# Two conditional layers on one core: unrolled groups of two pairs in place of a loop over turns of four

**Profile.** One profiled execution on the slowest core, in us unless ns is written; L12 is line 12 of the kernel. 1 busy time (PEld: TensorE's weight loads), 2 busy tenths in 40 slices (PEclk: granted clock), 3 DMA queues, 4 the chain that ended last, 5 costly groups with the idle time before them and its releaser, 6 DMA issues.

```text
span 58.7 us, 1400 instructions
## 1 busy us (share of the span) xinstructions
PE 54.5 (93%) x389; PEld 30.9 (53%) x389; DVE 28.4 (48%) x65; ACT 29.6 (50%) x62; POOL 15.1 (26%) x29
## 2 busy tenths in 40 slices
PE   2999999999999999999999999999999999999910
PEld 2756567488855545446454554446544446554600
DVE  1034119999966553225545633335752225555520
ACT  5505543758759932269960031999302279940000
POOL 3775000000036810025424000544220045404000
PEclk9999999999999999999999999999999999999998
DMA  0599999999999798973789999979899992002222
GB/s 0 163 379 360 293 367 336 376 387 383 381 385 368 244 242 185 336 247 87 225 197 329 292 321 344 315 193 306 247 325 353 328 359 87 9 0 89 89 89 89
DMA packets 15591, 14.82 MB, mean 253 GB/s; under 512 B 1178, under 2 KB 15586, under 8 KB 15586
## 3 DMA queue, kind: packets, MB, share of 16 engines
q1 hardware_dynamic: 15360, 14.68, 76.9%
q10 hardware_dynamic: 194, 0.08, 0.5%
q0 software_dynamic: 32, 0.00, 0.0%
HBM read 12.67 MB, written 2.10 MB: 252 GB/s over the span
## 4 chain that ended last, share of the span: by engine, by line
PE 77%; DMA 7%; ACTq 5%; ACT 3%; issue 1%; DVE 1%; DVEq 0%
PE ps_prod L481 27%; PE ps_prod L459 24%; PE ps_x1T L467 9%; DMA bias_tables<-in_L_cond_bias 7%; PE ps_xT L448 6%; PE ps_x1T L431 2%; ACTq L271 2%; PE ps_prod L431 2%; ACT L250 1%; PE ps_prod L436 1%; ACT w_ring L282 1%; PE ps_xT L436 1%; PE ps_prod L519 1%; PE ps_prod L521 1%; ACTq L253 1%
## 5 line engine op out<-in xcount | busy, mean ns | idle before, releaser
L241 POOL TENSOR_TENSOR x_bias_ring<-x_ring,bias_rows 128x256 f32<-128x256 f32 x16 | 11.7, 730 | 36.7 <-DVE x_ring L335 24.4
L282 ACT ACTIVATE w_ring<-w_T 128x512 f32 x32 | 17.7, 620 | 3.5 <-issue 2.7
L459 PE MATMUL ps_prod<-w_ring,xT_ring 128*64 128x256 f32 x128 | 17.2, 389 | 0.3 <-ACT xT_ring L261 0.2
L481 PE MATMUL ps_prod<-w_ring,x1T_ring 128*64 128x256 f32 x128 | 17.1, 391 | 0.0
L261 ACT ACTIVATE xT_ring<-ps_xT 128x256 f32<-128x256 f32 x16 | 6.0, 377 | 14.7 <-PE ps_xT L448 14.6
L355 DVE TENSOR_TENSOR out_ring<-ps_prod,x_bias_ring 128x256 f32<-128x256 f32 x16 | 6.8, 425 | 10.5 <-PE ps_prod L481 10.5
L335 DVE TENSOR_TENSOR x_ring<-ps_prod,x_ring 128x256 f32<-128x256 f32 x16 | 6.8, 423 | 9.9 <-PE ps_prod L459 9.9
L459 PEld LDWEIGHTS ps_prod<-w_ring,xT_ring 128*64 128x64 f32 x128 | 8.2, 136 | 5.4 <-issue 2.4
L481 PEld LDWEIGHTS ps_prod<-w_ring,x1T_ring 128*64 128x64 f32 x128 | 7.9, 136 | 4.9 <-issue 2.3
L448 PE MATMUL ps_xT<-identity,x_ring 128*128 128x128 f32 x32 | 7.3, 328 | 0.0
L467 PE MATMUL ps_x1T<-identity,x_ring 128*128 128x128 f32 x32 | 7.0, 301 | 0.0
(11 more groups left out here) (44 smaller groups left out, 25.0 us busy)
## 6 DMA issues: line engine op xcount, KB each, us to landing
w_ring<-in_L_cond_weight SPq DMA_DIRECT2D x32, 256.0 KB, 4.3
out<-out_ring SPq DMA_DIRECT2D x16, 128.0 KB, 3.7
w_nat<-in_L_cond_weight SPq DMA_DIRECT2D x2, 768.0 KB, 6.0
x_ring<-in_x SPq DMA_DIRECT2D x12, 128.0 KB, 3.7
x_ring<-in_x SPq DMA_DIRECT2D x1, 512.0 KB, 3.4
w_nat<-in_L_cond_weight SPq DMA_DIRECT2D x1, 512.0 KB, 7.6
bias_tables<-in_L_cond_bias ACTq DMA_DIRECT2D x1, 64.0 KB
cat_row<-in_itok_B ACTq DMA_DIRECT2D x1, 0.1 KB
```

The source lines that it names most:

```text
L241: nc.gpsimd.tensor_tensor(x1_bias_ring[:, u, :], x1_ring[:, u, :], bias_rows[:, bass.ds(QUAD * turn + u, 1)].rearrange("p j d -> p (j d)") ...
L282: last = nc.scalar.activation(w1_ring[:, u, h].rearrange("p k o -> p (k o)"), w1_T[:, bass.ds(subs[2 * u + h], 1)].rearrange("p a k o -> p ...
L459: last = nc.tensor.matmul(ps_prod0[u % 2][half, 0:D], xT_ring[:, u, k, half], w0_ring[:, u, h, k, :], start=(k == 0), stop=(k == K - 1))
L481: last = nc.tensor.matmul(ps_prod1[u % 2][half, 0:D], x1T_ring[:, u, k, half], w1_ring[:, u, h, k, :], start=(k == 0), stop=(k == K - 1))
```

**Timings so far.**

| | before |
|---|---|
| time, median of 3 runs | 60.09 us |
| span of the profiled execution | 58.7 us |
| PE (TensorE matmul) busy | 54.5 us, 93% |
| DVE busy | 28.4 us, 48% |
| ACT busy | 29.6 us, 50% |
| POOL busy | 15.1 us, 26% |
| bytes moved by DMA, mean rate | 14.82 MB, 253 GB/s |
| DMA packets under 2 KB | 15586 of 15591 |

**Task.**

```python
# x (32, 64, 256) f32; category ids in 2..61, subject ids in 0..7, one of each per batch
# W0 (64, 256, 256), b0 (64, 256); W1 (8, 256, 256), b1 (8, 256), all f32
def reference(x, cat, sub, W0, b0, W1, b1):
    x = x + jnp.einsum('bli,bio->blo', x, W0[cat]) + b0[cat][:, None, :]
    x = x + jnp.einsum('bnh,boh->bno', x, W1[sub]) + b1[sub][:, None, :]
    return x
```

**Change tried.** The loops are unrolled and the pairs go in groups of two ("duos"). All of W0's picked matrices, all of x and the whole output get buffers of their own, so that no load waits for a buffer. x of a duo is transposed by four transposes, then written back by one copy of 128x512; the same for x1, so that 8 transposes of one duo stand together. The identity is added to W1^T as it is copied out of PSUM (by VectorE alone), which brings in the residual x1 of the second layer. b1 is added by one bf16 matmul per pair that starts the accumulation of the second product: its operand b1_parts holds b1 cut in three bf16 parts, and sub_select holds the one-hot of the subjects. GpSimd's addition falls away, and the last operation of VectorE is a copy. The input dimension is split as (p k) in place of (k p), so that a partition's weights are one run of 2 KB in memory; the transposes read with a stride of two elements. The warm-up has 12 matmuls in place of 15.

```diff
-    w0_rows = w0.rearrange("c (k p) o -> c p k o", p=P)
-    w1_rows = w1.rearrange("s (k p) h -> p s k h", p=P)
+    w0_rows = w0.rearrange("c (p k) o -> c p k o", k=K)
+    w1_rows = w1.rearrange("s (p m) h -> p s m h", m=K)
...
+        w0_all = sbuf("w0_all", [P, B, K, D])
+        x_all = sbuf("x_all", [P, PAIRS, D])
+        out_all = sbuf("out_all", [P, PAIRS, D])
+        ps_xT = psum("ps_xT")
+        ps_x1T = psum("ps_x1T")
+        ps_prod0 = [psum(f"ps_prod0{i}") for i in range(2)]
+        ps_prod1 = [psum(f"ps_prod1{i}") for i in range(4)]
...
         def _(sp):
+            load_x(0)
             load_w1(0)
+            load_w1(1)
             sp.wait_ge(cat_loaded, 16)
-            with sp.Fori(1, TURNS) as turn:
-                cats = categories(turn)
-                for u in range(QUAD):
-                    sp.wait_ge(x1_ready, QUAD * turn + u + 1 - QUAD)
-                    load_x(turn, u)
-                    load_w0(u, cats)
-                store_turn(turn - 1)
-            store_turn(TURNS - 1)
+            cats = categories(0)
+            load_w0(0, cats)
+            load_w0(1, cats)
+            load_x(1)
+            load_w1(2)
+            load_w1(3)
+            load_w0(2, cats)
+            load_w0(3, cats)
+            load_x(2)
+            for quad in range(1, 4):
+                cats = categories(quad)
+                for pair in range(4 * quad, 4 * quad + 4):
+                    load_w0(pair, cats)
+                    if pair % 2 and pair // 2 + 1 < DUOS:
+                        load_x(pair // 2 + 1)
+            for j in range(DUOS - 1):
+                store(2 * j, 2 * j + 2)
+            store(PAIRS - 2, PAIRS - 1)
+            store(PAIRS - 1, PAIRS)
...
         def _(pool):
+            nc.gpsimd.memset(b1_left[:, :], 0.0).then_inc(b1_zeroed, 1)
...
+            pool.wait_ge(b1_zeroed, 1)
+            for part in range(PARTS):
+                pool.dma_start(b1_left[part * GROUP:part * GROUP + S, :], b1).then_inc(b1_loaded, 16)
...
         def _(act):
+            copy_xT(0)
             act.wait_ge(sub_loaded, 16)
+            subs = subjects(0)
+            copy_xT(1)
+            act.wait_ge(w1_ready, S)
+            for j in range(DUOS):
+                if j % 2 == 0 and j:
+                    subs = subjects(j // 2)
+                pick_w1(2 * j, subs)
+                pick_w1(2 * j + 1, subs)
+                if j + 2 < DUOS:
+                    copy_xT(j + 2)
...
         def _(dve):
+            def copy_w1T(s):
+                dve.wait_ge(w1_filled, s + 1)
+                nc.vector.tensor_tensor(
+                    w1_T[:, s].rearrange("p k (o m) -> p k m o", m=K),
+                    ps_prod1[s % 4][:, :].rearrange("p (k m o) -> p k m o", k=K, m=K),
+                    eye[:, :, :].rearrange("p (k m) o -> p k m o", k=K), ALU.add).then_inc(w1_ready, 1)
...
+            def copy_out(pair):
+                dve.wait_ge(prod1_done, pair + 1)
+                nc.vector.tensor_copy(out_all[:, pair, :], ps_prod1[pair % 4][:, 0:D]
+                                      ).then_inc(out_ready, 1)
...
+            dve.wait_ge(eye_ready, 2)
+            for s in range(4):
+                copy_w1T(s)
...
+            nc.vector.tensor_scalar(cat_hot[:, :], cat_bcast[:, :], cat_index[:, 0:1], None,
+                                    ALU.is_equal).then_inc(cat_hot_ready, 1)
+            dve.wait_ge(sub_bcast_loaded, 16)
+            nc.vector.tensor_scalar(sub_hot[:, :], sub_bcast[:, :], sub_index[:, 0:1], None,
+                                    ALU.is_equal).then_inc(sub_hot_ready, 1)
+            dve.wait_ge(b1_loaded, 16 * PARTS)
+            nc.vector.tensor_copy(b1_parts[:, :], b1_left[:, :]).then_inc(b1_cut, 1)
+            for part in range(1, PARTS):
+                start = part * GROUP
+                for at in range(start, PARTS * GROUP, GROUP):
+                    dve.wait_ge(b1_cut, 1 if part == 1 else PARTS)
+                    nc.vector.tensor_tensor(b1_left[at:at + GROUP, :], b1_left[at:at + GROUP, :],
+                                            b1_parts[at:at + GROUP, :], ALU.subtract).then_inc(b1_rest, 1)
+                for i, at in enumerate(range(start, PARTS * GROUP, GROUP)):
+                    dve.wait_ge(b1_rest, 2 if part == 1 else PARTS)
+                    nc.vector.tensor_copy(b1_parts[at:at + GROUP, :], b1_left[at:at + GROUP, :]
+                                          ).then_inc(b1_cut, 1)
+            dve.wait_ge(sub_hot_ready, 1)
+            nc.vector.tensor_copy(sub_select[:, :, :],
+                                  sub_hot[:, :].unsqueeze(2).to_broadcast([PARTS * GROUP, B, L])
                                   ).then_inc(select_ready, 1)
+            dve.wait_ge(b0_gathered, 1)
+            nc.vector.tensor_copy(b0_cols[:, :, :], ps_b0).then_inc(b0_ready, 1)
+
+            add_x(0)
+            add_x(1)
+            for s in range(4, S):
+                copy_w1T(s)
             dve.wait_ge(b0_ready, 1)
+            copy_x1T(0)
+            for j in range(1, DUOS):
+                add_x(2 * j)
+                add_x(2 * j + 1)
+                copy_out(2 * j - 2)
+                copy_out(2 * j - 1)
+                copy_x1T(j)
+            copy_out(PAIRS - 2)
+            copy_out(PAIRS - 1)
...
         def _(pe):
+            def transpose_x1(j):
+                pe.wait_ge(x1_ready, 2 * j + 2)
                 for k in range(K):
+                    for u in range(2):
+                        col = (2 * k + u) * P
+                        last = nc.tensor.transpose(ps_x1T[:, col:col + P],
+                                                   x1_ring[:, (2 * j + u) % 4, k:D:K], identity)
+                last.then_inc(x1T_filled, 1)
+
+            def start_with_b1(pair):
+                if pair >= 4:
+                    pe.wait_ge(out_ready, pair - 3)
+                nc.tensor.matmul(ps_prod1[pair % 4][:, 0:D],
+                                 sub_select[:, 2 * pair:2 * pair + 2, :].rearrange("r b l -> r (b l)"),
+                                 b1_parts[:, :], start=True, stop=False)
...
+            transpose_x(0)
+            for s in range(4):
+                transpose_w1(s)
+            pe.wait_ge(cat_hot_ready, 1)
             for k in range(K):
+                last = nc.tensor.matmul(ps_b0[:, k, :], b0_table[:, k:D:K], cat_hot[:, :],
+                                        start=True, stop=True)
+            last.then_inc(b0_gathered, 1)
+            multiply_w0(0)
+            multiply_w0(1)
+            transpose_x(1)
+            for s in range(4, S):
+                transpose_w1(s)
+            pe.wait_ge(b1_cut, 4)
+            pe.wait_ge(select_ready, 1)
+            pe.wait_ge(w1_ready, S)
+            pe.wait_ge(b0_ready, 1)
+            for j in range(DUOS):
+                transpose_x1(j)
+                if j + 2 < DUOS:
+                    transpose_x(j + 2)
+                start_with_b1(2 * j)
+                start_with_b1(2 * j + 1)
+                if j + 1 < DUOS:
+                    multiply_w0(2 * j + 2)
+                    multiply_w0(2 * j + 3)
+                multiply_w1(2 * j)
+                multiply_w1(2 * j + 1)
```

More of the change, by code:

```diff
@@ L82, in two_conditional_layers @@
         w1_nat = sbuf("w1_nat", [P, S, K, D])
         w1_T = sbuf("w1_T", [P, S, K, D])
[L84 to L93, removed]
@@ L94, in two_conditional_layers @@
-        ps_prod0 = [psum(f"ps_prod0{i}") for i in range(2)]
[L95 to L101, removed]
+        w1_ring = sbuf("w1_ring", [P, 8, K, D])
+        x_all = sbuf("x_all", [P, PAIRS, D])
+        out_all = sbuf("out_all", [P, PAIRS, D])
@@ new lines, in two_conditional_layers @@
+        x_loaded = [sem(f"x_loaded{j}") for j in range(DUOS)]
+        w0_loaded = [sem(f"w0_loaded{j}") for j in range(PAIRS)]
+        w1_loaded = [sem(f"w1_loaded{i}") for i in range(S // 2)]
+        out_stored = sem("out_stored")
+        warm_zeroed = sem("warm_zeroed")
+        eye_zeroed = sem("eye_zeroed")
+        eye_ready = sem("eye_ready")
+        b1_zeroed = sem("b1_zeroed")
+        index_ready = sem("index_ready")
+        cat_hot_ready = sem("cat_hot_ready")
+        sub_hot_ready = sem("sub_hot_ready")
@@ L140, in two_conditional_layers @@
         block = ctx.enter_context(nc.Block())
[L144 to L153, removed]
@@ L155, in _, with load_x @@
         @block.sync
         def _(sp):
[L157 to L166, removed]
+            def load_x(j):
+                sp.dma_start(x_all[:, 2 * j:2 * j + 2, :],
+                             x_pairs[2 * j:2 * j + 2].rearrange("j p d -> p j d")
+                             ).then_inc(x_loaded[j], 16)
@@ L175, in categories, with load_w0 @@
                     min_val=0, max_val=C - 1, skip_runtime_bounds_check_because=IDS_IN_RANGE)
                 return cats
-            def store_turn(turn):
-                for u in range(QUAD):
[L181 to L187, removed]
```

(175 more changed lines are left out.)

268 lines of the change are left out of this document (83 added, 185 removed).

**Effect.** The edit cost 4.4% of the run time.

| | before | after |
|---|---|---|
| time, median | 60.36 us (60.02 to 61.94, 4 runs) | 63.14 us (62.72 to 63.70, 4 runs) |
| ratio to before | 1 | 1.0445, 95% interval 1.036 to 1.053 |
| span of the profiled execution | 58.7 us | 61.8 us |
| PE busy | 54.5 us | 52.2 us |
| ACT busy | 29.6 us | 23.2 us |

The profiled execution of the changed kernel took 63.70 us, the longest of the four; the others had spans of 60.8 to 61.4 us with a clock of 0.917 or 0.944, so the profile overstates the loss by some tenths of a us. A ratio compares only executions within 1.5% of the fastest of their kernel, while the medians take in all of them, so a ratio can differ from the quotient of two medians.

A forecast was written before the change was run, and what follows sets the result against it. The prediction took TensorE, 93% busy, to bound the kernel from about 8 us on. From 60.09 us it took off 2.9 us for the groups and added 0.8 us for the start: 58.0 us, range 55.9 to 60.4 us.

The forecast's parts named there:

- TensorE's work in the groups: Products and transposes after the start-up: 40.0 us before, predicted 37.1 us, so 2.9 us less.
- changes between products and transposes: TensorE in the groups: each change costs about 0.15 us; 7.8 us in all before, 2.4 us afterwards.
- two b1 matmuls: Added TensorE work in the groups: 16 x 0.11 = 1.8 us over all eight groups.
- The last group's wait for its x1^T copy: End of the groups: nothing hides this copy, so TensorE waits an estimated 0.6 us.
- The start, 0.8 us later: Start-up before the groups: VectorE does nearly all of it alone, so TensorE begins them near 16.7 us, 0.8 us later.
- The terms it names: VectorE's start-up after b1 lands: seven b1 cuts 2.4 us, selector 1.2, b0 and two additions 1.0, four W1^T copies 2.7.
- GpSimd's work and the DMA waits leave a path that they are not on.: Whole kernel: neither lies on the chain of waits, so removing them was counted as no gain.
- The way to a slower kernel: Ahead of the groups: TensorE idles some 4 us, returns at the lower clock, b1 lands late; 3 us more, 61.0 us.

**Why the prediction was wrong.**

The prediction was 58.0 us, faster; the kernel takes 63.14 us against 60.36, ratio 1.0445. The step that failed is the length of the start-up: 0.8 us longer in the prediction, 5.4 us longer in the profile.

**The main cause.** The start-up was strung on one late load, and what followed it ran one step after another, most of it at half the clock. In the kernel before, TensorE has x, the bias gathers and single W1 matrices to work on and is busy 4.86 of the 5 us from 5 to 10 us. In the changed one, TensorE and VectorE both have the first four W1 ahead of nearly everything else in program order (TensorE only warm-up matmuls and x of the first two pairs). The second W1 load landed at 9.1 us; TensorE idled from 6.4 to 9.15 us, its clock fell to 1.2 GHz until 18.6 us, and the start-up matmuls behind (b0, two W0 products, x, four W1) took 8.1 us where they take 5.1 at 2.4 GHz. At the end TensorE waited another 1.3 us for VectorE's last W1^T copies, before which VectorE had itself idled 1.5 us for the transposes. The closing groups began at 21.37 us, against 15.94 for the same stretch before: 5.4 us lost, against 2.2 us won in the groups.

That the loss lies in the start is shown from both sides. The groups (of two pairs each, from the first x1 transposes to the last product) took 37.85 us in the changed kernel and in four altered ones whose starts lay between 18.95 and 20.29 us; only where the low clock reached into the first group, with one W1 load alone, did they take longer (39.54 us), and with dummy matmuls alone they took 37.61. And with three edits to the start, one W1 load, ScalarE taking four copies and dummy matmuls in TensorE's idle stretches, the kernel was about level with the one before (61.42 against 61.12 us in the median; the identity is left out of ScalarE's copies there).

How the 5.4 us divide is shown only in part. In the profile with all three edits W1 landed as late as in the changed kernel, at 9.0 us, but the clock held and the groups began at 18.95 us: 2.4 us earlier than in the changed kernel, and still 3.0 us later than in the kernel before, with 10.0 us of steps between the landing and the groups. These 3.0 us are the load and the order of work together, and no run separates them. Singly, only filling the idle stretches gave a gain clear of the noise: it brought the ratio from 1.045 to 1.016, about 1.7 us, which makes the clock the largest term measured by itself, though no profile shows that start at the full clock. One W1 load in place of two alone brought 1.037, and ScalarE's four copies alone 1.038, both with intervals that overlap that of the changed kernel. The edits don't add up singly, because the idle time, and with it the low clock, moves to the next wait: with one load, TensorE idled 2.1 us for VectorE and the first group's products took 3.30 us in place of 1.88. And in the kernel with one load and ScalarE's copies two executions took 62.5 and 62.7 us at the full clock, so something beside the clock varies as well.

**TensorE's work in the groups, predicted at 37.1 us where it had 40.0.** Right in kind: the 14 changes between products and transposes per four pairs became four, and two b1 matmuls take 0.22 us. It measured 37.85 us. The term left out is the stride: transposes that read every second element load their weights in 207 ns instead of 141, and in a single execution with neighbouring elements (the same work on permuted inputs) the groups took 36.87 us, 1.0 us less. The last group's wait for its x1^T copy was 0.8 us, where 0.6 was estimated.

**The start, 0.8 us later.** This is the step that failed. The prediction laid VectorE's operations end to end: four W1^T copies done near 8 us, b1 landed near 9 us, then cuts of b1, selector, additions and four more copies, so that the groups begin near 16.7 us. They began at 21.37. The operations cost what the trace of the kernel before had shown. (The terms it names come to 7.3 us behind 9 us, so 16.3; the other 0.4 us has no term.) The beginning was wrong, by an estimate of when the loads arrive: the first four copies ended at 11.9 us and the cuts began at 12.07, 3.1 us late, since the second W1 load took 7.3 us from issue to landing, as the DMA rate fell to 104 GB/s from 4 to 5 us. And the prediction took TensorE's own start-up work as free, while VectorE waited 0.4 us for a W0 product and 1.5 us for W1 transposes, a stretch that began at half the clock.

**"GpSimd's work and the DMA waits leave a path that they are not on."** True of the groups: TensorE never waited there for W0, for x or for a buffer. False of the start, where one DMA wait heads the chain with 12% of the span.

**The way to a slower kernel.** It was named: TensorE idle, back at the lower clock, and a late load, 61.0 us; the kernel is slower than even that. The idle stretch was placed just ahead of the groups, some 4 us long; the one that counted began at 6.4 us, so the start ran at 1.2 GHz from 8.4 to 18.6 us. The late load was W1's, not b1's: b1 wasn't waited for.

What the Trainium skill, "TensorE: Matmul & The Clock Gate", section "HAM oscillation — how this bites in real kernels", says of a kernel whose short bursts alternate with DMA waits, that each wait can bring the clock down and the next burst starts cold, is what this trace shows: 2.7 us of waiting for W1, and a granted clock of 0.50 when work began again. Not every wait did so: with all three edits TensorE idled 1.75 us for W1 and the clock stayed at 1.00.

The DMA side stays open in part. With ScalarE's small loads (broadcast ids, b0 table) moved from 1.65 to 3 us, in a single execution, the second W1 load landed at 7.8 us and the dip in the rate came at 6 us instead of 4; but it came at 6 us as well with one W1 load and the small loads unmoved. One 1 MB load in place of the two landed at 6.9, 7.0, 7.0 and 9.0 us in four profiles. The Trainium skill, "DMA: Bandwidth & Descriptors", section "Issuing engines are not separate DMA queues", states that transfers started by different engines run on the same 16 DMA engines and interleave. How far small transfers hold up a large one no run here separates.

**What to carry to other kernels.**

When a change lightens the steady part of a kernel, lay the new program order of each engine beside the landing times of the first loads before you count the gain: an engine that has its first big load ahead of all other work passes the whole wait on, and TensorE pays twice, by the idle time and by the clock behind it. Grouping the transposes of several tiles is worth having (0.15 us per change of kind here). To keep the old start, which filled the wait for W1 with work that doesn't need it and left the copies on two engines, is the fix that the record suggests; no run here joined it to the new groups.

Price a new access pattern, too, even one that only changes a slice: the stride of two that bought 2 KB runs cost 1.0 us on TensorE, and no load was waited for in the groups that could have paid for it.

**What the runs showed of the hardware that was not expected.**

- A weight load of 128x128 f32 whose source steps by two elements takes 207 ns, one with neighbouring elements 141 ns.
- The length of a wait doesn't tell by itself whether TensorE's clock falls. It was down behind idle stretches of 2.7 us (the changed kernel) and 2.2 us (one load and ScalarE's copies), but also behind two of 0.8 and 1.0 us (the kernel with dummy matmuls, in its profile: at 1.2 GHz from 12 us on), and it stayed up through 1.75 us (all three edits). With one W1 load it fell only after work had begun again behind 2.1 us: TensorE resumed at 18.57 us, and the granted clock was 1.00 from 19 to 20 us, 0.64 from 20 to 21 us and 0.50 from 21 to 23 us.
- The granted clock that the profile shows for the first microseconds doesn't fit what the matmuls took: the 12 warm-up matmuls took 2.7 us, 0.23 us each, with the clock shown as 1.00; later ones of the same shape took 0.11 us.
- The same 1 MB load, first but one in its queue, landed after 5.6 to 7.7 us in four profiles, in programs that issue the same DMAs ahead of it.
